# Another order of work between TensorE, VectorE, ScalarE and GpSimd: initial Sinkhorn steps in three pieces, exponentials among the relus, normalisation behind a Sinkhorn unit

**Profiler page.** The page is one execution under the profiler, slowest core; times in us unless marked ns, Lnnn a source line. Parts: engine busy times, 40 slices in busy tenths (PEclk is TensorE's granted clock), DMA queues, the critical chain, the costliest instruction groups (busy, mean ns, idle before and its releaser), DMA issues.

```text
span 862.3 us, 14026 instructions
## 1 busy us (share of the span) xinstructions
PE 734.9 (85%) x2938; PEld 491.3 (57%) x2938; DVE 702.2 (81%) x3157; ACT 250.6 (29%) x476; POOL 426.7 (49%) x546
## 2 busy tenths in 40 slices
PE   5888988028999999869999999699999779899993
PEld 3763456026756757546567575475685437556751
DVE  7899999999997999889989998899989996821013
ACT  2251345013313415323134163230341023213300
POOL 3123364267049706691398056922890459457005
PEclk9998999557999999989999999899999959999998
DMA  8211042000030100030121000200010002001001
GB/s 249 93 36 64 0 145 76 0 0 1 2 110 26 62 1 2 1 98 0 39 96 61 1 0 0 99 1 13 26 62 2 1 1 98 1 12 38 1 0 49
DMA packets 20200, 33.80 MB, mean 39 GB/s; under 512 B 3976, under 2 KB 5128, under 8 KB 20128
## 3 DMA queue, kind: packets, MB, share of 16 engines
q1 hardware_dynamic: 20128, 33.06, 11.5%
HBM read 24.66 MB, written 8.39 MB: 38 GB/s over the span
## 4 chain that ended last, share of the span: by engine, by line
DVE 37%; PE 36%; issue 21%; DVEq 3%; ACT 1%; POOL 1%; DMA 0%; POOLq 0%; ACTq 0%
PE sb L531 17%; DVE x L1121 10%; PE ub L531 9%; PE rb L531 8%; DVE uv L1150 5%; DVE red L1149 3%; DVE uv L1145 3%; DVE red L1143 2%; DVE kt L1141 2%; DVE kt L1147 2%; DVEq L1157 2%; DVE bst L1227 1%; DVE z L1225 1%; PE tb L531 1%; DVE lz L1095 0%
## 5 line engine op out<-in xcount | busy, mean ns | idle before, releaser
L531 PE MATMUL sb<-dn,rT 128*128 128x512 f32 x512 | 233.9, 604 | 0.0
L1121 DVE SCALAR_TENSOR_TENSOR x<-h,coef,x 128x128 f32<-128x128 f32 x384 | 164.8, 474 | 5.4 <-issue 4.7
L360 POOL TENSOR_TENSOR held<-none 128x1 f32<-128x1 f32 x84 | 18.8, 224 | 297.0 <-DVE mv L1230 229.8
L531 PEld LDWEIGHTS sb<-dn,rT 128*128 128x128 f32 x512 | 96.7, 192 | 101.1 <-issue 98.6
L531 PE MATMUL ub<-x1T_hi,w_hi 128*128 128x512 f32 x256 | 74.2, 413 | 19.3 <-ACT rT L892 13.4
L1149 DVE TENSOR_REDUCE red<-kt 128x16 f32<-128x64 f32 (+1 forms) x356 | 82.4, 267 | 2.5 <-DVE red L1149 0.9
L531 PE MATMUL ub<-plus,x1T_lo 128*128 128x128 f32 x128 | 30.2, 364 | 58.2 <-ACT x1T_lo L765 29.3
L912 ACT ACTIVATE rts<-rb,rw 128x512 f32<-128x512 f32 x32 | 22.0, 687 | 186.7 <-PE rb L531 186.7
L1225 DVE TENSOR_TENSOR z<-sb,rts 128x512 f32<-128x512 f32 x32 | 21.5, 672 | 65.2 <-issue 45.4
L1150 DVE RECIPROCAL uv<-red 128x16 f32<-128x16 f32 (+1 forms) x356 | 71.7, 239 | 1.6
L1145 DVE RECIPROCAL uv<-red 128x16 f32<-128x16 f32 (+1 forms) x356 | 71.7, 239 | 0.0
(11 more groups left out here) (197 smaller groups left out, 1383.6 us busy)
## 6 DMA issues: line engine op xcount, KB each, us to landing
xin<-in_x_dram SPq DMA_DIRECT2D x32, 256.0 KB, 5.0
x<-in_x_dram SPq DMA_DIRECT2D x32, 256.0 KB, 2.7
out_dram<-x SPq DMA_DIRECT2D x32, 256.0 KB, 2.0
dn<-in_L_ffn_up_w_dram SPq DMA_DIRECT2D x1, 2048.0 KB, 10.1
dn<-in_L_ffn_down_w_dram SPq DMA_DIRECT2D x1, 2048.0 KB, 10.4
h<-in_L_cond_weight_dram SPq DMA_DIRECT2D x1, 1024.0 KB, 8.7
z<-in_L_ffn_fc_w_dram SPq DMA_DIRECT2D x2, 512.0 KB, 7.7
rT<-in_L_cond_weights_dram SPq DMA_DIRECT2D x4, 64.0 KB, 4.7
```

What stands on the lines that cost most here:

```text
L531: return nc.tensor.matmul(o, lhsT=l, rhs=r, start=start, stop=stop)
L1121: v.scalar_tensor_tensor(xs, src, c, xs, ALU.mult, ALU.add).then_inc(mix, 1)
```

**Starting point.**

| what | value |
|---|---|
| time, median of 3 runs | 862.03 us (861.11 to 865.2) |
| profiled execution, its own time | 863.98 us |
| its span in the trace | 862.3 us |
| TensorE matmul busy | 734.9 us (85%) |
| VectorE busy | 702.2 us (81%) |
| GpSimd busy | 426.7 us (49%) |
| ScalarE busy | 250.6 us (29%) |
| mean granted TensorE clock | 0.934 |
| chain that ended last | DVE 37%, PE 36%, issue 21%, DVEq 3% |

**Task.**

```python
# layer 0: y = a 32x32 matrix per sequence position, chosen by a condition; then, per row,
h = einsum('bct,bcd->bdt', x, weights[condition])
xn = h * rsqrt(mean(h * h) + eps)
H_res = sinkhorn(xn @ W_res.T + H_res_base)      # 4x4 per row, 50 rounds: rows, then columns
H_pre, H_post = softmax(xn @ W_pre.T + ...), softmax(xn @ W_post.T + ...)
H_res = (1 - g) * I + g * H_res
x = x + H_res @ streams(h) + outer(H_post, (H_pre @ streams(h)) @ W_branch)   # "mixing"
# layer 1: a linear layer (weights folded into those that follow), then
up = relu(u @ up_w.T ...) ** 2;  shared = up @ down_w
routed = (u @ fc1 @ expert @ fc2) * sum(top2(u @ gate_w))
x = x + layernorm(shared + routed) * gamma + beta
```

**Patch.** It changes the order of work on three engines; no operation is added or dropped. On VectorE, `first` becomes three functions, with the mixings of tiles 4 and 5 between them, which no longer share their time with Sinkhorn units 0 and 1; these now go with tiles 6 and 7, and units 2 and 3 stand alone. A unit stands between most `norm` and their `normalise`, and `normalise` of tiles 4 and 5 comes ahead of the last units. On ScalarE the first exponentials move from the end of the quarter before to the third and fifth relu of group 0, and those of `absorb` from behind the second to behind the fifth relu of group 1. On GpSimd `branch_input` is split in two, and every `finish` follows its `inverse_deviation`.

```diff
@@ -259,7 +259,7 @@
         PARTS = ((0, 0), (1, 0), (0, 1))
         GATES_AT = 2
         BRANCH_AT = 4
-        ABSORB_AT = 1
+        ABSORB_AT = 4
         Z = 4
         POST, SMX, XP, COEF, AB = 11, 2, 6, 3, 3
 
@@ -387,11 +387,12 @@
             inverse_rms(0, L0T, 1)
             diagonals(1)
 
-            def branch_input(q, par):
-
-                pool.wait_ge(smx_ok, q + 1)
-                hold()
-                for n in range(NS):
+            def branch_input(q, par, streams=range(NS)):
+
+                if 0 in streams:
+                    pool.wait_ge(smx_ok, q + 1)
+                    hold()
+                for n in streams:
                     if n > 1:
                         pool.wait_ge(xp_st, XP * q + 2 * n - 1)
                         hold()
@@ -487,22 +488,28 @@
                 inverse_deviation(n, 0)
                 add_beta(0)
                 finish(n, 0)
+                if more:
+                    branch_input(q + 1, 1 - par, range(0, 2))
                 inverse_deviation(n + 1, 1)
                 low_rows(q, 1)
                 add_beta(1)
                 finish(n + 1, 1)
+                inverse_deviation(n + 2, 2)
                 if more:
-                    branch_input(q + 1, 1 - par)
-                for t in range(2, GT):
-                    inverse_deviation(n + t, t)
-                    add_beta(t)
-                    finish(n + t, t)
+                    branch_input(q + 1, 1 - par, range(2, NS))
+                add_beta(2)
+                finish(n + 2, 2)
+                inverse_deviation(n + 3, 3)
+                add_beta(3)
+                finish(n + 3, 3)
                 if prepares:
                     diagonals(q + 2)
                 for t in range(GT, QT):
                     add_beta(t)
                 inverse_deviation(n + 4, 4)
+                finish(n + 4, 4)
                 inverse_deviation(n + 5, 5)
+                finish(n + 5, 5)
                 for t in range(GT):
                     ahead(t)
                     if more and not prepares and t:
@@ -515,10 +522,9 @@
                     inverse_rms(q + 2, RING + LOOPT * (q + 1), 0)
                     inverse_rms(q + 2, RING + LOOPT * (q + 1), 1)
                 inverse_deviation(n + 6, 6)
-                finish(n + 4, 4)
+                finish(n + 6, 6)
                 inverse_deviation(n + 7, 7)
-                for t in range(GT + 1, QT):
-                    finish(n + t, t)
+                finish(n + 7, 7)
 
             with pool.Fori(0, NQ - 2) as q:
                 quarter(q, q % 2, True, True)
@@ -860,6 +866,8 @@
             def sink_first(q):
                 sink(q, 1, soft[:, :, :, :], soft[:, :, :, :], ACT.Exp)
                 sink(q, 2, kt[:, :, :, :], lzr[:, :, :, :], ACT.Exp)
+
+            def sink_kernel(q):
                 sink(q, 3, kep, lz[:, :, :, :], ACT.Exp)
 
             def sink_absorb(q):
@@ -867,6 +875,7 @@
                 sink(q, 5, kep, lz[:, :, :, :], ACT.Exp)
 
             sink_first(0)
+            sink_kernel(0)
             for l in range(LC):
                 out_of(N_G1 + l, gT[:, 0, l, :], PB[(N_G1 + l) % 4][:, :])
             for n, use in enumerate(SPLIT):
@@ -895,6 +904,10 @@
                         if c == GATES_AT:
                             act.wait_ge(gate_ps, NG * q + g + 1)
                             copy(gts, RB[0:2 * NE, :]).then_inc(gT_ok, 1)
+                        if more and (g, c) == (0, 2):
+                            sink_first(q + 1)
+                        if more and (g, c) == (0, 4):
+                            sink_kernel(q + 1)
                         if more and (g, c) == (1, ABSORB_AT):
                             sink_absorb(q + 1)
                         if more and (g, c) == (1, BRANCH_AT):
@@ -919,12 +932,10 @@
                     high_rows(q + 1, 0)
                     for j in range(GT):
                         parts(q + 1, 0, j)
-                    sink_first(q + 2)
                 elif more:
                     high_rows_and_parts(q + 1, 0)
 
             high_rows_and_parts(0, 0)
-            sink_first(1)
             with act.Fori(0, NQ - 2) as q:
                 quarter(q, RING + LOOPT * q, q % 2, True, True)
             quarter(NQ - 2, RING + LOOPT * (NQ - 2), (NQ - 2) % 2, True, False)
             link(v.tensor_scalar(gsig[:, 3:4], gsig[:, 2:3], -1.0, 1.0, ALU.mult, ALU.add))
-            def first(q):
...
+            def first_scaled(q):
...
                 step(v.tensor_reduce(red[:, 0, :, :], lz[:, :, :, :], AX.X, ALU.max))
                 v.tensor_tensor(lzr[:, :, :, :], lz[:, :, :, :], rows, ALU.subtract).then_inc(sk_ready, 1)
+
+            def first_columns(q):
...
                 dve.wait_ge(sk_ready, SKA * q + 2)
                 step(v.tensor_reduce(red[:, 1, :, :], lzr[:, :, :, :].rearrange("p t i j -> p t j i"), AX.X, ALU.max))
                 v.tensor_tensor(lz[:, :, :, :], lzr[:, :, :, :], cols, ALU.subtract).then_inc(sk_ready, 1)
-                served(2)
+                served(q, 2)
                 step(v.tensor_reduce(red[:, 0, :, :], kt[:, :, :, :], AX.X, ALU.add))
                 step(v.reciprocal(uv[:, 0, :, :], red[:, 0, :, :]))
-                served(3)
+
+            def first_kernel(q):
...
+                served(q, 3)
@@ -1193,7 +1221,9 @@
                 v.tensor_scalar(coef[:, :, 0:16:NS + 1], coef[:, :, 0:16:NS + 1], gsig[:, 3:4], None, ALU.add).then_inc(coef_st, 1)
                 dve.wait_ge(coef_st, n + 3)
 
-            first(0)
+            first_scaled(0)
+            first_columns(0)
+            first_kernel(0)
             softmaxes(0)
             iterations(0, 0, 1)
             units(0, 0, ABSORB)
@@ -1256,44 +1286,51 @@
                         mixing(q + 1, t, 1 - par, RING + YT + LOOPT * q)
 
                 if more:
-                    first(q + 1)
+                    first_scaled(q + 1)
+                mixing(q, GT, par)
+                if more:
+                    first_columns(q + 1)
+                mixing(q, GT + 1, par)
+                if more:
+                    first_kernel(q + 1)
+                routing(q, 0)
+                if more:
                     iterations(q + 1, 0, 1)
-                early(0, GT)
-                early(1, GT + 1)
-                routing(q, 0)
-                early(2, GT + 2)
-                early(3, GT + 3)
+                early(0, GT + 2)
+                early(1, GT + 3)
                 norm(q, 0)
                 if more:
                     softmaxes(q + 1)
+                sinkhorn(2, 1)
                 normalise(q, 0)
                 norm(q, 1)
+                sinkhorn(3, 1)
+                normalise(q, 1)
+                norm(q, 2)
                 sinkhorn(4, 1)
-                normalise(q, 1)
+                normalise(q, 2)
                 sinkhorn(5, 1)
-                norm(q, 2)
+                norm(q, GT - 1)
                 sinkhorn(6, 1)
-                sinkhorn(ABSORB - 1, 1)
+                normalise(q, GT - 1)
+                sinkhorn(7, 1)
                 if more:
                     absorb(q + 1)
-                norm(q, GT - 1)
-                normalise(q, 2)
-                sinkhorn(ABSORB, 1)
-                normalise(q, GT - 1)
-                sinkhorn(ABSORB + 1, 2)
+                sinkhorn(8, 1)
                 routing(q, 1)
-                sinkhorn(ABSORB + 3, UNITS - ABSORB - 5)
+                sinkhorn(9, 3)
                 norm(q, GT)
-                sinkhorn(UNITS - 2, 1)
+                sinkhorn(12, 1)
+                normalise(q, GT)
                 norm(q, GT + 1)
-                sinkhorn(UNITS - 1, 1)
+                sinkhorn(13, 1)
+                normalise(q, GT + 1)
+                sinkhorn(14, 2)
                 if more:
                     last(q + 1)
                 for t in range(GT):
                     ahead(t)
-                normalise(q, GT)
                 norm(q, GT + 2)
-                normalise(q, GT + 1)
                 normalise(q, GT + 2)
                 norm(q, GT + 3)
                 normalise(q, GT + 3)
```

More of the change, by code:

```diff
@@ L1032, in _, with served, step @@
             link(v.tensor_scalar(gsig[:, 3:4], gsig[:, 2:3], -1.0, 1.0, ALU.mult, ALU.add))
-            def first(q):
-                n = [0]
-                def step(i, wait=True):
+            n = [0]
+            def served(q, kk):
+                dve.wait_ge(sk_act, SKA * q + kk)
+            def first_scaled(q):
+                n[0] = 0
+                def step(i):
                     n[0] += 1
                     i.then_inc(post, 1)
[L1041 to L1045, removed]
+                    dve.wait_ge(post, POST * q + n[0])
                 dve.wait_ge(lg_rd, q + 1)
@@ L1057, in first, with step @@
                 step(v.tensor_scalar(lz16, lg[:, :, 0:16], INV_TAU, None, ALU.mult))
-                rows, cols = (red[:, 0, :, :].unsqueeze(3).to_broadcast([P, QT, NS, NS]),
```

(8 more changed lines are left out.)

**Predicted.** VectorE and TensorE were both nearly full, with ScalarE's service of the absorption setting quarter length. A 30 us cost against gains of 13.6, 5.2 and 3 made about 8 us slower: 870 us, range 853 to 881.

**After the run.** The edit cost 3.0% of the run time.

The changed kernel takes 887.8 us (median of 4 runs, 887.58 to 888.51) against 861.58 us before: 1.030 times as long, 95% interval 1.027 to 1.033. The profiled execution took 887.75 us, its span is 886.0 us.

The account below looks back on a forecast made before the run.

Parts of the forecast that it names:

- That the place of ScalarE's exponentials sets the length of a quarter: At the absorption after the eighth Sinkhorn unit: when ScalarE serves it sets quarter length; three later absorptions cost 30 us.
- The 11.4 us by which the logarithm should come later: Absorption's logarithm on ScalarE moves from 451.92 to behind the fifth relu's square, ending at 463.29: 11.4 us later against TensorE.
- That VectorE's new order only fills a wait for ScalarE: Mixings outside Sinkhorn units cost VectorE time, but this was expected to fill its wait for ScalarE; no cost was counted.
- the end of the kernel: Behind the last variance GpSimd keeps one tile's pair instead of three; it starts at 851.82, not 857.06: 5.2 us less.
- TensorE's wait for the relu: First exponentials no longer hold ScalarE while VectorE finishes the quarter before: 6.8 us in two of four quarters, 13.6 gained.
- the wait for routing: Routing comes earlier, which may return some 3 of TensorE's 8.6 us of waits for it.
- TensorE's 16.6 us: TensorE's gains in the sum: 13.6 us from two removed waits and 3 from earlier routing.
- That the first quarter loses most: The first quarter loses most, since it had no wait for the first exponentials to give back; no size given.
- The way named to the other side: VectorE's idle time hidden, later absorption met without a wait, removed waits and end gains kept: about 846 us; no separate chance.

**Why the prediction was wrong.**

It forecast a slower kernel, 870 us with 881 us as the upper end, and the kernel takes 887.8 us. That it got slower was right, but for another reason than the one given; the main cause is the place of `branch_input`, GpSimd's work for the next quarter's mixings, in GpSimd's list: with that work placed later, and nothing else changed, the kernel took 870.6 us.

- **That the place of ScalarE's exponentials sets the length of a quarter** was the step that failed. It priced moving the absorption's logarithm from the second to the fifth relu at 10 us in each of three quarters, 30 us. The absorption did come 14.5, 10.0 and 8.6 us later, 33.1 us in all, so the size was near, but by luck: VectorE, which before the change had waited 5.80, 3.37 and 5.06 us for the logarithm, now waited 0.32, 0.32 and 0.52 us, and ScalarE waited for VectorE, 2.45 and 0.86 us in two of the three quarters. With the exponentials put back to the second relu, and nothing else, the kernel took 919.3 us, some 30 us more. The later place is fitted to a VectorE that comes late, and the prediction never asked when VectorE would come.
- **The 11.4 us by which the logarithm should come later** were read from the old timeline of the relus, which the change moves as well. In the second quarter, counted from VectorE's first Sinkhorn step, the fifth relu's square ended after 91.1 us before the change, after 88.9 us in the changed kernel, and after 82.0 us with GpSimd's branch input placed later. In the first quarter it hardly moved (92.7, 93.3 and 92.6 us).
- **That VectorE's new order only fills a wait for ScalarE** is the other side of the same error. From its first Sinkhorn step to the absorption VectorE takes 96.1, 90.0 and 90.5 us instead of 81.6, 80.0 and 81.9.
- **GpSimd's order was left out of the sum but for the end of the kernel.** It is the main cause. VectorE now normalises tiles 0 to 3 ahead of the absorption; before, tiles 2 and 3 came behind it. Each normalisation needs a deviation from GpSimd, and GpSimd's list has the branch input between those deviations, 6.2 us in its first piece and some 9 us in its second (two products of 1.9 us, two sums of 2.4 to 2.5 us and the small waits between). VectorE waits for deviations, its normalisations take up to 2.27 us beside GpSimd's products instead of 0.54, TensorE waits up to 5.1 us at a time for low rows (`low_rows`) behind the same piece, and the relu that precedes ScalarE's exponentials comes later. With nothing changed but the two pieces placed one or two tiles later, the kernel took 870.6 us, 1.007 times the time before instead of 1.030; the normalisations then waited 14.9 us less and took 8.4 us less. With the branch input in one piece at its old place it took 913.8 us, with a wait of 15 us for one deviation in each of three quarters. That the place is the cause and not the cut is shown by the two together.
- **The gains** came about on their own engines: TensorE's wait for the relu (13.4 us) vanished, the wait for routing fell by 6.8 us where 3 were counted, and from the last statistics to the last sum's end the kernel needs 6.2 us (877.31 to 883.51) instead of 10.7 (849.0 to 859.7), 4.5 us where 5.2 were counted: the last tile's pair could not start at 851.82, as its normalisation only ended at 853.36. The end was a real gain. But the sum took TensorE's 16.6 us off the whole time, and this made it too low: nothing came back between an absorption and the next quarter's start (1.3 and 0.6 us more), and only 6.4 us between the third absorption and the last statistics, a stretch that holds the last quarter, which computes no Sinkhorn rounds. The rest went into new waits: TensorE's longest wait for copied rows, from 280 us on, grew from 2.8 to 10.3 us.
- **That the first quarter loses most** came true, 14.5 us, but by another way than the one named, that it had no wait of TensorE to give back. VectorE waited there 5.09 and 2.21 us for the first exponentials at their new places. ScalarE reached them 17.2 us after VectorE's first Sinkhorn step, and 6.2 us after it in the second quarter, where VectorE did not wait.
- **The way named to the other side**, that the gains are kept if VectorE's pauses are hidden, did not occur: with the branch input moved away 0.7% of loss remains.

That rest is read from the trace only. In the kernel with the later branch input the first quarter takes 188.1 us instead of 176.2, the second 178.2 instead of 174.4, and what follows 306.7 instead of 315.7. In the first quarter VectorE again meets ScalarE's exponentials at their new places, 5.16 and 2.20 us of wait, and these use up what the shorter first part saves in the second quarter (40.1 us instead of 47.5 to the statistics of tile 0; in the first 46.1 instead of 46.4). It also waits 3.84 us for the logarithm, but there it had waited 5.80 us before the change. No run took these waits away by themselves, so how much of the 11.9 us lost in that quarter they cause stays open. Putting back the whole first part of the quarter did not pay: together with the later branch input it took 880.1 us, and VectorE then waited 24.8 us for the logarithm; with the exponentials at the second relu as well it took 886.5 us, and the statistics of tile 4 then waited for TensorE's product. In the new order four Sinkhorn units stand between those statistics and the end of the Sinkhorn rounds, where there were two, so they can no longer come late.

**What to carry to other kernels.**

When work is moved on one engine, list what each moved step needs from the other engines, and ask of each of their lists what now stands in front of it: a deadline that moved forward on VectorE is met only if GpSimd's list moves with it. A wait that the profile calls "issue" ahead of an instruction with several releasers is followed up in the other engines' timelines at the same microsecond. And a place in a third engine's list, such as the relu behind which an exponential stands, is good only for one arrival time: it is settled last.

The Trainium skill, page "PSUM — Partial Sum Buffer", section "Engine vs sequencer instructions", says that the lists of ScalarE, VectorE and GpSimd are strictly first in, first out. The trace of the run with the branch input in one piece agrees: a deviation whose longest step takes 0.55 us stood behind 15.6 us of other work.

**What was not expected of the hardware.**

The mixing of one tile alone (15 operations of 128x128) took VectorE 8.3 us beside a busy GpSimd (391.51 to 399.84). The next tile's, in the same quarter of the changed kernel, took 4.7 us (401.85 to 406.58), as GpSimd went quiet at 403.5 us. So GpSimd's place in time sets not only when VectorE may start, but also how long it takes.
